# Attention pass: x loaded as f32 and cast on the engines, weight loads in pieces, variance moved on VectorE

**Profiler page.** How to read it: one execution, slowest core, us unless ns; L and a number is a source line. 1 busy time by engine, 2 the same in 40 slices (tenths; PEclk the granted TensorE clock), 3 DMA queues, 4 the chain that set the end, 5 groups by cost and what they waited for, 6 DMA issues and landing times.

```text
span 936.2 us, 12385 instructions; the slowest of 8 cores (929.6 to 936.2 us)
## 1 busy us (share of the span) xinstructions
PE 890.8 (95%) x4212; PEld 403.9 (43%) x4297; DVE 409.5 (44%) x656; ACT 261.5 (28%) x389; POOL 230.6 (25%) x203
## 2 busy tenths in 40 slices
PE   2699998999999999999999999999999999999997
PEld 0244443444444344444444444444444444444443
DVE  1333322313322536726725653672672565353263
ACT  2567331331111531330412313133041231311200
POOL 1001000000000562425508225252540822520000
PEclk9799998999999999999999999999999999999999
DMA  9579999124624000130040022013004002001002
GB/s 171 87 127 138 168 212 170 23 46 78 103 60 165 1 1 0 46 135 1 1 180 1 1 90 90 1 46 135 1 1 181 1 1 91 1 1 55 36 1 90
DMA packets 10892, 64.08 MB, mean 68 GB/s; under 512 B 2512, under 2 KB 2896, under 8 KB 7248
## 3 DMA queue, kind: packets, MB, share of 16 engines
q0 software_dynamic: 3456, 27.99, 18.2%
q1 hardware_dynamic: 7376, 35.31, 10.1%
HBM read 74.50 MB, written 16.78 MB: 97 GB/s over the span
## 4 chain that ended last, share of the span: by engine, by line
PE 90%; DMA 5%; DVE 2%; ACT 1%; issue 1%; DVEq 0%; ACTq 0%; POOLq 0%
PE pb L426 23%; PE pb L460 23%; PE pb L340 17%; PE pb L474 12%; PE pb L294 4%; DMA WQb<-WQ 4%; PE pb L276 3%; DMA x<-xT 2%; PE pb L470 2%; PE pb L466 1%; PE pb L442 1%; PE pb L436 1%; ACT xsq L796 1%; PE pb L481 1%; DVE cumS L685 1%
## 5 line engine op out<-in xcount | busy, mean ns | idle before, releaser
L891 ACT ACTIVATE hsb<-pb,r1bS 128x512 bf16<-128x512 f32 x128 | 87.8, 687 | 228.5 <-PE pb L426 224.6
L460 PE MATMUL pb<-yn,R1Tb 128*128 128x512 bf16 x500 | 120.3, 379 | 2.4 <-DVE cumS L685 1.7
L426 PE MATMUL pb<-yn,AhF 128*128 128x512 bf16 x501 | 119.9, 379 | 2.0 <-DVE R1Tb L592 1.1
L474 PE MATMUL pb<-P,UO 128*128 128x512 bf16 x501 | 119.2, 379 | 0.4
L426 PE MATMUL pb<-yn,AhI 128*128 128x512 bf16 x502 | 114.0, 379 | 0.5
L1005 POOL TENSOR_TENSOR yn<-ybuf,accM 128x512 bf16<-128x512 f32 x56 | 69.0, 1270 | 156.3 <-ACT accM L911 156.3
L674 DVE TENSOR_TENSOR_SCAN cumS<-onesCol,carry,pb 128x512 f32<-128x512 f32 x56 | 71.6, 1279 | 79.6 <-PE pb L460 79.6
L460 PEld LDWEIGHTS pb<-yn,R1Tb 128*128 128x128 bf16 x512 | 49.8, 99 | 60.9 <-issue 3.1
L474 PEld LDWEIGHTS pb<-P,UO 128*128 128x128 bf16 x512 | 50.1, 98 | 60.2
L426 PEld LDWEIGHTS pb<-yn,AhF 128*128 128x128 bf16 x512 | 49.3, 98 | 61.3 <-issue 2.9
L426 PEld LDWEIGHTS pb<-yn,AhI 128*128 128x128 bf16 x512 | 49.4, 98 | 60.3 <-issue 2.0
(11 more groups left out here) (178 smaller groups left out, 943.5 us busy)
## 6 DMA issues: line engine op xcount, KB each, us to landing
ybuf<-xT SPq DMA_DIRECT2D x8, 2048.0 KB, 8.6
outT<-ybuf SPq DMA_DIRECT2D x32, 512.0 KB, 2.6
x<-xT POOLq DMA_DIRECT2D x8, 1024.0 KB, 12.2
Ub<-U POOLq DMA_DIRECT2D x1, 2048.0 KB, 22.4
WOTb<-WOT POOLq DMA_DIRECT2D x1, 2048.0 KB, 34.1
R1Tb<-R1T POOLq DMA_DIRECT2D x1, 2048.0 KB, 46.4
WQb<-WQ POOLq DMA_DIRECT2D x1, 2048.0 KB, 34.2
WINTb<-WINT POOLq DMA_DIRECT2D x1, 2048.0 KB, 21.9
```

Of the source, the lines that this page charges most:

```text
L426: i = e.matmul(bank[n % 2], w[:, c * D + jc * 128:c * D + (jc + 1) * 128], rch(yn[s % 2], c), start=(c == 0), stop=(c == NCH - 1))
L460: i = e.matmul(bank[k], w[:, c * KR + (kc % 4) * 128:c * KR + (kc % 4 + 1) * 128], rch(yn[s % 2], c), start=(c == 0), stop=(c == NCH - 1))
L474: i = e.matmul(bank[k], UO[:, kc * D + dc * 128:kc * D + (dc + 1) * 128], rch(P2, kc), start=False, stop=(kc == NCH - 1))
L891: e.activation(hsb[n % 6], bank[n % 2], AF.Gelu, bias=r1bS[:, k % 8:k % 8 + 1]).then_inc(S["gelu"], 1)
```

**Timings so far.**

| | us |
|---|---|
| median of 3 runs | 937.08 |
| the profiled execution, its own time | 937.98 |
| its span (slowest core, core 6) | 936.2 |
| TensorE busy | 890.8 (95%) |
| GpSimd busy | 230.6 (25%) |
| TensorE waits before 150 us: for the first x tile | 16.7 |
| for the squares `xsq`, 2 times | 10.2 |
| for `WQb`, once | 3.2 |

**Task.**

```python
# x: (8, 4096, 1024) f32
x = x + attn(layernorm(x))
x = x + ffn(layernorm(x))

def attn(x):                       # attention over channels, 8 heads of 16
    xn = x * rsqrt(mean(x * x) + EPS) * norm_weight
    q, k, v = split(xn @ w_qkv.T)  # 3 x 128 columns
    q, k = l2norm over the 4096 tokens; q = q * exp(temperature)
    attn = softmax(q @ k.T)        # 16 x 16 for each head
    return (attn @ v) @ w_out.T

def ffn(x):                        # two branches of 8 experts, rank 64
    Q, K = x @ W_Q.T, x @ W_K.T
    invQ, invK = Q @ W_inv.T, K @ W_inv.T
    branch = ((Q_side @ V) * cumsum(K_side @ W) * softmax(router(Q_side))) @ U
    return (fwd + alpha * inv) @ W_O.T
```

**Patch.** The three buffers of a tile of x are now f32 and use the space of `AhF`, `AhI` and of `AvF` and `AvI` together, which are filled only later; x comes by the queue of SyncE. VectorE casts tiles 0 and 1 to bf16, GpSimd tiles 2 to 7; the squares are taken from the f32 tile. There are three bf16 buffers instead of four. U and W_O are loaded in four pieces each, one piece when each tile of x has landed. W_Q is asked for after these and R1, once its space is free. On VectorE the variance of t+1 stands, from t = 1 on, behind the evictions of t and ahead of the copy of its transposes. The order of the first loads is new: gamma, temperature, x 0, the q, k, v weights, x 1, x 2, the small ones.

```diff
+    xf = [AhF.bitcast(F32), AhI.bitcast(F32), AvFI.bitcast(F32)]
+    x16 = [at(f"x16_{i}", [128, NCH * TILE], BF16, (48 + 8 * i) * KB) for i in range(3)]
...
 def a_stats(t):                                   # TensorE
-    e.wait_ge(S[f"x_in{t % 4}"], 16 * (t // 4 + 1))
+    e.wait_ge(S["a_cast"], t + 1)
...
+def a_cast(t):                                    # VectorE
+    e.wait_ge(S[f"x_in{t % 3}"], 16 * (t // 3 + 1))
+    if t >= 3:
+        e.wait_ge(S["a_qkv"], 3 * (t - 2))
+    e.tensor_copy(x16[t % 3], xf[t % 3]).then_inc(S["a_cast"], 1)
+
+a_cast(0)
...
+        a_cast(1)
         a_var(0)
         for t in range(NT):
-            if t + 1 < NT:
+            if t == 0:
+                a_var(1)
+            a_qkv(t)
+            if 1 <= t and t + 1 < NT:
                 a_var(t + 1)
-            a_qkv(t)
             a_trs(t)
...
 def a_sq(t):                                      # ScalarE
-    e.activation(xsq, x16[t % 4], AF.Square).then_inc(S["a_sq"], 1)
+    e.activation(xsq, xf[t % 3], AF.Square).then_inc(S["a_sq"], 1)
...
+def x_load(t):                                    # SyncE
+    if t >= 3:
+        e.wait_ge(S["a_cast"], t - 2)
+        e.wait_ge(S["a_sq"], t - 2)
+    e.dma_start(out=xf[t % 3], in_=dx[t * 128:(t + 1) * 128, :]).then_inc(S[f"x_in{t % 3}"], 16)
...
-        for t in range(4, NT):                    # GpSimd
-            x_load(t)
-        load(Ub, "U", "ld_U")
-        load(WOTb, "WOT", "ld_WOT")
+        for t in range(NT):
+            e.wait_ge(S[f"x_in{t % 3}"], 16 * (t // 3 + 1))
+            dst, name = ((Ub, "U"), (WOTb, "WOT"))[t // 4]
+            piece = slice(t % 4 * 2048, (t % 4 + 1) * 2048)
+            e.dma_start(out=dst[:, piece], in_=dw[name][:, piece]).then_inc(S["ld_" + name], 16)
+            if t >= 2:
+                if t >= 3:
+                    e.wait_ge(S["a_qkv"], 3 * (t - 2))
+                e.wait_ge(S["a_cast"], t)
+                e.tensor_copy(x16[t % 3], xf[t % 3]).then_inc(S["a_cast"], 1)
         load(bTb, "bT", "ld_bT")
         load(R1Tb, "R1T", "ld_R1T")
+        e.wait_ge(S["wq_c"], NCH)
+        load(WQb, "WQ", "ld_WQ")
         e.wait_ge(S["a_qkv"], 3 * NT)
-        e.wait_ge(S["a_sq"], NT)
         load(woutb, "woutT", "ld_wout")
-        e.wait_ge(S["a_gram"], NT)
-        e.wait_ge(S["a_nsq"], 2 * NT)
-        load(WQb, "WQ", "ld_WQ")
```

More of the change, by code:

```diff
@@ L152, in build_program @@
     AhI = sb("AhI", [128, NCH * D], BF16)
-    AvF = sb("AvF", [128, NCH * KR], BF16)
-    AvI = sb("AvI", [128, NCH * KR], BF16)
+    AvFI = sb("AvFI", [128, 2 * NCH * KR], BF16)
+    AvF, AvI = AvFI[:, 0:NCH * KR], AvFI[:, NCH * KR:2 * NCH * KR]
     R1Tb = nc.alloc_sbuf_tensor("R1Tb", [128, NCH * D], BF16)
@@ L223, in build_program @@
     Cb = at("Cb", [128, NCH * KR], BF16, 48 * KB)
[L225 to L232, removed]
+    xf = [AhF.bitcast(F32), AhI.bitcast(F32), AvFI.bitcast(F32)]
+    x16 = [at(f"x16_{i}", [128, NCH * TILE], BF16, (48 + 8 * i) * KB) for i in range(3)]
+    xsq = at("xsq", [128, NCH * TILE], BF16, 72 * KB)
+    wqf = at("wqf", [128, NCH * 384], F32, 32 * KB)
+    wqc = at("wqc", [128, NCH * 384], BF16, 80 * KB)
+    qk = [at(f"qk{i}", [128, 2 * TILE], BF16, (86 + 2 * i) * KB) for i in range(2)]
+    trs = [at(f"trs{i}", [128, 1024], BF16, (90 + 2 * i) * KB) for i in range(2)]
+    nsqj = at("nsqj", [128, TILE], BF16, 94 * KB)
+    ssb = [ssb0, at("ssb1", [128, TILE], F32, 95 * KB)]
     woutb = at("woutb", [128, D], BF16, 48 * KB)
@@ L260, in build_program @@
         "ld_U", "ld_WOT", "ld_WQ", "ld_R1T", "ld_WINT", "ld_Vf", "ld_Vix", "ld_WIN", "ld_Wiy",
-        "ld_WK", "ld_Wf", "x_in0", "x_in1", "x_in2", "x_in3", "y_in0", "y_in1", "y_in2", "out_st",
+        "ld_WK", "ld_Wf", "x_in0", "x_in1", "x_in2", "a_cast", "y_in0", "y_in1", "y_in2", "out_st",
         "consts", "wq_g", "wq_mean", "wq_c", "a_negm", "a_msq", "a_sq", "a_m2", "a_var", "a_ln", "a_s",
@@ L280, in a_stats @@
             b0 = 2 * (t % 2)
-            e.wait_ge(S[f"x_in{t % 4}"], 16 * (t // 4 + 1))
+            e.wait_ge(S["a_cast"], t + 1)
             if t >= 2:
                 e.wait_ge(S["a_var"], t - 1)
-            column_sums(b0, negid, x16[t % 4], S["a_negm"])
+            column_sums(b0, negid, x16[t % 3], S["a_negm"])
             e.wait_ge(S["a_sq"], t + 1)
@@ L294, in a_qkv @@
                     i = e.matmul(bank[4 + g % 2], wqc[:, c * 384 + oc * 128:c * 384 + (oc + 1) * 128],
-                                 rch(x16[t % 4], c), start=(c == 0), stop=(c == NCH - 1))
+                                 rch(x16[t % 3], c), start=(c == 0), stop=(c == NCH - 1))
                 i.then_inc(S["a_qkv"], 1)
@@ L353, in tensor_program @@
         e.wait_ge(S["a_var"], NT)
-        e.wait_ge(S["ld_U"], 16)
-        e.wait_ge(S["ld_WOT"], 16)
+        e.wait_ge(S["ld_U"], 64)
+        e.wait_ge(S["ld_WOT"], 64)
         fold_wide("UO", 0, 6, Ub, WOTb)
@@ L919, in sync_program @@
     def sync_program(e):
-        for dst, name in ((wqf, "wqkvT"), (gammaS, "gamma"), (tempS, "temp"), (identf, "ident"),
-                          (alphaS, "alpha"), (alpha16, "alpha16"), (r1bS, "r1b"),
+        def x_load(t):
[3 more added lines that the diff above has]
+            e.dma_start(out=xf[t % 3], in_=dx[t * 128:(t + 1) * 128, :]).then_inc(S[f"x_in{t % 3}"], 16)
+        e.dma_start(out=gammaS, in_=dw["gamma"]).then_inc(S["ld_gamma"], 16)
+        e.dma_start(out=tempS, in_=dw["temp"]).then_inc(S["ld_temp"], 16)
+        x_load(0)
+        e.dma_start(out=wqf, in_=dw["wqkvT"]).then_inc(S["ld_wqkv"], 16)
+        x_load(1)
+        x_load(2)
+        for dst, name in ((identf, "ident"), (alphaS, "alpha"), (alpha16, "alpha16"), (r1bS, "r1b"),
                           (r2bS, "r2b"), (ebS, "eb"), (nvinvS, "nvinv"), (selS, "sel")):
-            key = {"wqkvT": "ld_wqkv", "ident": "ld_identf"}.get(name, "ld_" + name)
+            key = {"ident": "ld_identf"}.get(name, "ld_" + name)
             e.dma_start(out=dst, in_=dw[name]).then_inc(S[key], 16)
+        for t in range(3, NT):
+            x_load(t)
         def load(s):
@@ L929, in sync_program @@
         e.wait_ge(S["a_qkv"], 3 * NT)
-        e.wait_ge(S["a_sq"], NT)
+        e.wait_ge(S["a_msq"], NT)
         e.dma_start(out=maskS, in_=dw["mask"]).then_inc(S["ld_mask"], 16)
@@ L949, in load @@
             e.dma_start(out=dst, in_=dw[name]).then_inc(S[key], 16)
[L951 to L957, removed]
-            x_load(t)
-            if t == 0:
-                load(identb, "ident", "ld_identb")
-        for t in range(4, NT):
-            x_load(t)
-        load(Ub, "U", "ld_U")
-        load(WOTb, "WOT", "ld_WOT")
+        load(identb, "ident", "ld_identb")
+        for t in range(NT):
+            e.wait_ge(S[f"x_in{t % 3}"], 16 * (t // 3 + 1))
+            dst, name = ((Ub, "U"), (WOTb, "WOT"))[t // 4]
[6 more added lines that the diff above has]
+                e.tensor_copy(x16[t % 3], xf[t % 3]).then_inc(S["a_cast"], 1)
         load(bTb, "bT", "ld_bT")
         load(R1Tb, "R1T", "ld_R1T")
+        e.wait_ge(S["wq_c"], NCH)
+        load(WQb, "WQ", "ld_WQ")
         e.wait_ge(S["a_qkv"], 3 * NT)
-        e.wait_ge(S["a_sq"], NT)
         load(woutb, "woutT", "ld_wout")
-        e.wait_ge(S["a_gram"], NT)
-        e.wait_ge(S["a_nsq"], 2 * NT)
-        load(WQb, "WQ", "ld_WQ")
         load(R2b, "R2", "ld_R2")
```

**Outcome.** New time over old: 1.0356, so slower.

The changed kernel took 970.24 us (median of 6 runs, 969.58 to 970.65), the kernel before in the same rounds 936.91. The ratio is 1.0356, 95% interval 1.0341 to 1.0370: slower by 33.3 us. One of the six executions of the kernel before, at 1069.68 us, ran in a slow state and is left out of the ratio. In the profiled execution the time was 970.11 us and the span of the slowest core (core 4) 968.4 us, where it had been 936.2.

What follows compares the result with a forecast made beforehand. The prediction took TensorE as the limit in the attention pass, with squares ready only just in time. It summed 24 (pauses) + 10 (clock) + 1 (start) - 6.6 (WQ) = 28 us, from 937 to 965 us, range 950 to 980.

Steps and rivals of the forecast that it cites:

- 1 us at the start: Start of the kernel: the earlier first tile and the later third about cancel; 1 us more was allowed.
- The main cause: Attention pass, from the second tile on: variance behind the three evictions makes ScalarE's squares end at 78.74 instead of 73.55 us.
- The pause: TensorE's wait for the late squares in tiles 3 to 7: 4.8 us each, 24 us in all.
- The clock: Lower TensorE clock from the five pauses: each up to 3.4 us, taken as 2 us, 10 us in all.
- The gain at W_Q: Before WQb: earlier request for WQ, and W_O and U no longer in one heap, remove pause and slow clock, -6.6 us.
- The cast on GpSimd: Casting x: 0.82 us for a 512-column chunk, so about 6.5 us for a tile, which fits into the pace.
- The delay that was put on the third tile: Start of the attention pass: the GpSimd cast was to delay the third tile a little.
- The opposite case: Squares not behind the moved variance, as TensorE waits there anyway; only WQ's 6.6 us count, about 930 us; faster by over 0.2%: 0.06.

**Why the prediction was right.**

The prediction was 965 us, between 950 and 980, from a loss of 24 us of pauses, 10 us of clock, 1 us at the start and a gain of 6.6 us. Measured: 970.24 us, 33.3 us slower. On the slowest cores the same four terms measured 23.5, 15.4, 0 and 6.1 us, 32.7 in all.

**The main cause was seen.** The change moves VectorE's variance of tile t+1 behind the evictions of tile t. ScalarE's program has the logarithm and exponential of that variance ahead of the squares of tile t+2; it stood idle 10.14 us for the variance and took the squares only behind it. So the squares come later by the length of the wait, and they had only 0.4 us to spare (ready at 73.55, taken at 73.96 us in the kernel before). TensorE then waits 4.69 us for them in each of five tiles and works on at the lower clock, and a tile takes 17.06 us instead of 9.30. With the reordering alone in the old kernel the time was 971.86 us; with it alone taken back in the new kernel 934.13 us; and with the reordering left in but the squares ahead of the scale on ScalarE 934.11 us. These three bound it from both sides.

**The pause was sized right**: 4.8 us for a tile was worked out from the rows of the old timeline, 4.69 us was measured, in five tiles on the slowest core. On two of the eight cores one of the five was replaced by a wait of 3.3 or 3.5 us for the cast of the fourth tile.

**The clock was sized too low**, and this is the term that made the forecast 5 us short. It was taken as 2 us for a pause, 10 in all; the periods show 3.07 us each, 15.4 in all. No row stood behind the 2 us. The bound that was stated for it, 3.4 us, was the nearer value: it had been read off the kernel's own pause of 3.2 us at `WQb`, after which 16 matmuls took 6.55 us. The granted clock was 0.80 in every one of the five periods, and it went to 1.00 when 20 matmuls without a use were put into the pause, which brought the kernel down to 957.46 us and a tile to 14.15 us. That run gives 2.91 us of clock for a pause, close to the 3.07. The Trainium skill, page "TensorE: Matmul & The Clock Gate", section "HAM oscillation — how this bites in real kernels", describes a loop in which the clock falls in each turn's wait (there for a DMA) and every turn begins cold; this trace agrees, with 3.57 instead of 1.89 us for the eight matmuls behind each of the five pauses.

**The gain at W_Q was sized right, and credited too narrowly**: 6.6 us was said, 6.1 us is what the stretch from the fold to the end of the first group on `WQb` got shorter on the slowest core. It was ascribed to asking for W_Q earlier and to loading U and W_O in pieces. With the variance alone moved, and the loads as before, the wait for `WQb` went as well: W_Q landed in 24.1 us instead of 34.2. Why it did is open.

**The cast on GpSimd was sized wrongly, without harm here**: 6.5 us for a tile had been scaled up from a chunk of 512 columns at 0.82 us; the whole tile took 3.60 us. The delay that was put on the third tile did not come. The third eviction of tile 1 begins at 53.67 us on the slowest core of both kernels, so on them the new start neither wins nor loses before the pauses begin, where 1 us of loss had been allowed. That the two agree so closely is chance in part: over the eight cores the sums that begin beside it start at 53.2 to 55.8 us before and at 50.4 to 54.7 after. The fourth tile was late instead, on two cores of the changed kernel (3.3 and 3.5 us), and on one of the slowest cores with the variance put back (3.0 us), there behind a load that took 31.6 us to land, with a DMA share of 1.00.

**The opposite case**, some 930 us if the squares did not get stuck behind the variance, is what two of the experiments made, by putting the variance back or the squares ahead of the wait: 934 us. The rest of the change is worth 2.8 us of gain, less than the 6.6 us of that case.

**What to carry to other kernels.**

Before moving an instruction on one engine, follow who waits for it on the next engine, and what stands behind that wait in its queue: here the squares needed nothing of the variance and still paid for it. Work with early inputs and an early consumer belongs ahead of a wait that can grow. And price a repeated pause of TensorE with the clock it loses, read from a pause of like length in the same trace: here each 4.69 us of waiting cost 7.76 us.

**What the runs showed of the hardware.**

GpSimd casts a tile of 128x4096 from f32 to bf16 in 3.60 us, though a chunk of 128x512 takes 0.82 us. An estimate from these two: about 0.42 us of fixed cost and 0.78 ns for a column. VectorE took 2.29 us for the same 128x4096 cast (start 13.48 us in the kernel after), so GpSimd was 1.6 times slower:

```profile
13.48 2.29 DVE L550 CAST x<-AhF 128x4096 bf16<-128x4096 f32 x1 [10.25 <-DMA AhF<-xT]
...
35.12 3.61 POOL L986 CAST x<-AvFI 128x4096 bf16<-128x4096 f32 x1
```

The squares took 3.60 us on ScalarE whether they read bf16 or f32.
